# A state-space scan whose decay stays in its PSUM bank

### What is the reference?

```python
delta = softplus(einsum('er,brl->bel', dt_proj_w, dt_lo) + dt_proj_b)
A = -exp(A_log)
def step(state, xs):
    d_t, B_t, C_t, u_t = xs
    dA = exp(d_t[..., None] * A)                                  # decay
    state = state * dA + (d_t * u_t)[..., None] * B_t[:, None, :] # drive
    y_t = einsum('ben,bn->be', state, C_t)
```

### What was edited?

ScalarE writes the decay over the spread delta in the same PSUM bank, and VectorE scans it from there. The ring of six decay buffers in SBUF is dropped, and with it the zeros that GpSimd put into its first columns; ScalarE now clears these two columns in every unit with one more instruction. As the bank is in use until the scan has read it, TensorE waits for the scan of unit n - 2 before it spreads delta of unit n, where it waited for the exponentials of that unit. Delta is spread 2 units ahead, where it was 4, and the exponentials run 2 units ahead, where they were 3. The rule that held back a spread near a change of ScalarE's tables is gone.

```diff
-N_DECAY = 6
-SPREAD_AHEAD = 4
+SPREAD_AHEAD = 2
-HOLD = {1: 1, 2: 1, 3: 2, 4: 1}
 def spread_by(n, windows):
-    late = max(HOLD.get(n - w, 0) for w in windows)
-    return min(n + SPREAD_AHEAD - late, B * UNITS - 1)
+    return min(n + SPREAD_AHEAD, B * UNITS - 1)
-        decay = sb("decay", [P, N_DECAY, 2, L])
-                    pool.memset(decay[:, :, :, 0:1], 0.0).then_inc(zero_col, 1)
                 act.wait_ge(delta_spread, n + 1)
-                if n == 0:
-                    act.wait_ge(zero_col, 1)
-                if n >= N_DECAY:
-                    act.wait_ge(scanned, n - N_DECAY + 1)
                 for half in range(2):
...
-                    last = act.activation(decay[:, n % N_DECAY, half, 1:L], dec_ps[n % 2][:, half, 1:L], ACT.Exp,
+                    act.activation(dec_ps[n % 2][:, half, 1:L], dec_ps[n % 2][:, half, 1:L], ACT.Exp,
                                           scale=a_neg[:, col:col + 1])
-                last.then_inc(decay_ready, 1)
+                act.activation(dec_ps[n % 2][:, :, 0:1], dec_ps[n % 2][:, :, 0:1], ACT.Copy, scale=0.0).then_inc(decay_ready, 1)
                 elif kind == "ahead":
-                    for n in range(SPREAD_AHEAD - 1):
+                    for n in range(SPREAD_AHEAD):
                         decay_of(n)
                 elif kind == "unit":
-                    n = index(*step[1:]) + SPREAD_AHEAD - 1
+                    n = index(*step[1:]) + SPREAD_AHEAD
...
                     dve.tensor_tensor_scan(state[:, n % N_STATE].rearrange("p a t -> p (a t)"),
-                                           decay[:, n % N_DECAY].rearrange("p a t -> p (a t)"),
+                                           dec_ps[n % 2][:].rearrange("p a t -> p (a t)"),
                                            drive[:, n % N_DRIVE].rearrange("p a t -> p (a t)"), 0.0, ALU.mult,
                                            ALU.add).then_inc(scanned, 1)
...
                 if n >= 2:
-                    pe.wait_ge(decay_ready, n - 1)
+                    pe.wait_ge(scanned, n - 1)
                 spread(n, delta_h, dec_ps, delta_spread)
```

More of the change, by code:

```diff
@@ L327, in gated_block @@
         delta_lo_1, du_moved = sem("delta_lo_1"), sem("du_moved")
-        zero_col = sem("zero_col")
         delta_spread, du_spread, decay_ready, drive_ready, scanned, prod_ready, summed = (
```

### What did one profiled run look like?

The page is one execution under the profiler, slowest core; times in us unless marked ns, Lnnn a source line. Parts: engine busy times, 40 slices in busy tenths (PEclk is TensorE's granted clock), DMA queues, the critical chain, the costliest instruction groups (busy, mean ns, idle before and its releaser), DMA issues.

```text
span 281.2 us, 3858 instructions
## 1 busy us (share of the span) xinstructions
PE 211.0 (75%) x1311; PEld 161.1 (57%) x1311; DVE 244.9 (87%) x324; ACT 134.9 (48%) x255; POOL 148.4 (53%) x111
## 2 busy tenths in 40 slices
PE   7896678381938667789466999775649998679996
PEld 6574334250724445668235787654427886459994
DVE  0469999999999999999999999999997999773463
ACT  2557988066362473982913527945311356401310
POOL 8103649895866839918453449865361558400000
PEclk9978575555775957999987999899577999999999
DMA  4790000011000000300000002200000010000001
GB/s 122 220 407 29 0 2 0 0 38 37 2 0 0 0 0 2 76 2 1 0 0 0 2 0 68 47 0 2 0 0 0 0 42 1 2 0 0 21 19 37
DMA packets 6981, 8.31 MB, mean 30 GB/s; under 512 B 1898, under 2 KB 5298, under 8 KB 6962
## 3 DMA queue, kind: packets, MB, share of 16 engines
q1 hardware_dynamic: 6962, 8.07, 9.3%
HBM read 5.44 MB, written 1.05 MB: 23 GB/s over the span
## 4 chain that ended last, share of the span: by engine, by line
DVE 46%; PE 23%; issue 23%; POOL 2%; ACT 2%; DMA 1%; DVEq 1%; SPq 0%; POOLq 0%
DVE state L788 18%; DVE drive L688 8%; PE work L1054 6%; DVE beats L849 5%; PE work L1066 3%; PE work L1079 3%; PE dec_ps L1079 2%; DVE delta_h L382 2%; POOL prod L501 2%; DVE h L841 2%; PE work L979 1%; DMA ctx_sb<-in_ctx_dram 1%; PE drv_ps L1079 1%; PE y_ps L928 1%; PE drv_ps L890 1%
## 5 line engine op out<-in xcount | busy, mean ns | idle before, releaser
L501 POOL TENSOR_TENSOR prod<-state,bc 128x512 f32<-128x512 f32 x64 | 103.0, 1620 | 48.7 <-DVE state L788 43.6
L788 DVE TENSOR_TENSOR_SCAN state<-decay,drive 128x512 f32<-128x512 f32 x64 | 103.2, 1612 | 0.0
L534 ACT ACTIVATE decay<-dec_ps,a_neg 128x255 f32<-128x255 f32 x128 | 51.8, 476 | 55.6 <-PE dec_ps L890 55.3
L890 PE MATMUL drv_ps<-du_h,spread_r 128*128 128x256 f32 x128 | 37.9, 385 | 19.8 <-DVE drive L688 18.0
L890 PEld LDWEIGHTS drv_ps<-du_h,spread_r 128*128 128x128 f32 x128 | 25.5, 242 | 35.1 <-DVE drive L688 30.4
L688 DVE TENSOR_TENSOR drive<-drv_ps,bc 128x512 f32<-128x512 f32 x64 | 43.0, 673 | 0.2
L1054 PE MATMUL work<-xnt_lo,up_hi 128*128 128x256 f32 x120 | 36.1, 301 | 4.2 <-DVE xnt_lo L831 1.8
L890 PE MATMUL dec_ps<-delta_h,spread_r 128*128 128x256 f32 x128 | 30.3, 337 | 6.2 <-issue 4.7
L1054 PE MATMUL work<-xnt_hi,up_lo 128*128 128x256 f32 x120 | 34.3, 286 | 0.0
L1054 PE MATMUL work<-xnt_hi,up_hi 128*128 128x256 f32 x120 | 34.3, 286 | 0.0
L928 PE MATMUL y_ps<-prod,gather 128*32 128x256 f32 x256 | 24.9, 471 | 6.3 <-DVE mixed L802 6.3
(11 more groups left out here) (135 smaller groups left out, 353.6 us busy)
## 6 DMA issues: line engine op xcount, KB each, us to landing
du_h<-du_parts SPq DMA_DIRECT2D x12, 128.0 KB, 2.3
x_sb<-in_x_dram SPq DMA_DIRECT2D x4, 256.0 KB, 5.5
up_raw<-in_L_ffn_w_gate_dram SPq DMA_DIRECT2D x1, 1024.0 KB, 7.8
up_raw<-in_L_ffn_w_up_dram SPq DMA_DIRECT2D x1, 1024.0 KB, 9.6
down_sb<-in_L_ffn_w_down_dram SPq DMA_DIRECT2D x1, 1024.0 KB, 11.6
h<-in_L_xattn_conv_w_dram SPq DMA_DIRECT2D x1, 512.0 KB, 3.9
ctx_sb<-in_ctx_dram SPq DMA_DIRECT2D x4, 128.0 KB, 5.1
out_dram<-x_sb SPq DMA_DIRECT2D x2, 256.0 KB, 2.2
```

Of the source, the lines that this page charges most:

```text
L501: pool.tensor_tensor(prod[:, n % N_PROD], state[:, n % N_STATE], bc[:, b % 2, 1:2].broadcast_to([P, 2, L]), ALU.mult).then_inc(prod_ready, 1)
L534: last = act.activation(decay[:, n % N_DECAY, half, 1:L], dec_ps[n % 2][:, half, 1:L], ACT.Exp, scale=a_neg[:, col:col + 1])
L788: dve.tensor_tensor_scan(state[:, n % N_STATE].rearrange("p a t -> p (a t)"), decay[:, n % N_DECAY].rearrange("p a t -> p (a t)"), drive[: ...
L890: last = pe.matmul(dst[n % 2][:, half], spread_r[:, g % ES], src[:, b % 2, quad // 2, c], start=True, stop=True)
```

### How long did it take before?

| what | value |
|---|---|
| median time of 3 runs | 284.71 us (284.11 to 290.09) |
| span of the profiled execution | 281.2 us |
| mean granted TensorE clock in it | 0.836 |
| VectorE busy | 244.9 us (87%) |
| TensorE matmul busy | 211.0 us (75%) |
| GpSimd busy | 148.4 us (53%) |
| ScalarE busy | 134.9 us (48%) |
| the chain that ended last, by engine | VectorE 46%, TensorE 23%, issue 23% |

### Did it help?

Change in run time: +11.1%.

The median after the change is 317.04 us (315.66 to 317.29, 3 runs) against 284.71 us; the ratio is 1.1105, 95% interval 1.1048 to 1.1162, so 11% slower. The profiled execution took 317.29 us with a span of 315.6 us; the mean granted TensorE clock was 0.778.

A forecast was written before the change was run, and what follows sets the result against it. The prediction took VectorE to bound the kernel where the change acts. From 284.7 us it took off 22 us for shorter scans and added 12 us for late results: 275 us, 265 to 289 in 8 of 10 cases.

The forecast's parts named there:

- The bound: Before scans and drives VectorE idled 0.0 and 0.2 us, so saved scan time or late decays count almost one for one.
- The gain: VectorE's scan with its decay in PSUM is undisturbed by GpSimd: 1612 to about 1270 ns, 64 times, 22 us saved.
- The decay's loop: Refilling a bank after its scan: some 1.9 us against at least 2.6 us on VectorE, so quiet units don't stall.
- The column clear: In the bank's refill, ScalarE's clearing adds at most 0.47 us, the time of one exponential on 255 columns.
- The table changes: Silu stretch keeps ScalarE 5.8 us; two decays cover 4 to 5 us of VectorE: about 2 us lost, three times.
- the last term of the cost: TensorE enters each unit's slot after that unit's scan, so VectorE's same-slot results come late: about 6 us.
- strongest way to a slower kernel: Slots laid out for engines three or four units ahead stall VectorE 0.5 us per unit: 32 us more, 307 us.
- all slower cases together: Chance that the whole kernel gets slower: 0.18, beside 0.24 for within 2% and 0.58 for faster by over 2%.

### Why was the prediction wrong?

The forecast was 275 us with a range of 265 to 289; 317.04 us were measured. Its steps fared differently.

**The bound.** VectorE was taken as the engine that sets the time, because it hardly waited before its scans and drives, so that work saved there or a late result goes into the time almost one for one. That a late result costs its full delay was shown by no run apart from the rest. For saved work the step failed: with the change kept and the spread of delta moved one unit later in TensorE's list, VectorE had 32.7 us less work than before (244.9 to 212.2), yet the time fell by only 6.7 us (285.57 to 278.84). Of the chain that ended last, VectorE had 46% before the change and 30% after it, TensorE 23% and 35%.

**The gain.** The forecast took the scan from 1612 to about 1270 ns with its decay in PSUM, 22 us in all. It took 1212 ns, and 25.6 us were saved. The other 8.2 us of spared work lie in other VectorE instructions, such as three subtractions of 128x512 with both inputs in SBUF, 1689 ns in the mean before and 675 ns after. That GpSimd's reads lengthened these and the scans is argued from this, not shown by a run.

**The decay's loop.** The forecast held that refilling a bank only after its scan fits into quiet units. It does: three units from 126.86 to 131.49 us ran without a wait of VectorE, 1.71 us from scan to scan. The column clear, put at 0.47 us at most, took 145 ns.

**The table changes.** The forecast put the loss by ScalarE's absence in its silu stretches at about 2 us, three times. In none of the three did a scan wait. The scan waited once for long, 6.1 us, at another place, from 36.48 to 41.87 us, where ScalarE loads a table, works for the convolution and the mixer's gate, and loads a table again. So the sum of this term came out by luck. With two units of lead but the old wait, the whole reduction of depth cost 1.1% (288.14 against 285.57 us, ratio 1.0111).

**The step that failed** is the last term of the cost: "TensorE now enters each unit's slot after that unit's scan, so results that VectorE wants in the same slot come late: about 6 us (estimate)". The mechanism was named and mis-sized. The wait alone, put into the kernel before with decays still in SBUF and the spread two units ahead, took 330.55 us; the same kernel with that one wait put back to the exponentials took 288.14 us. So this wait cost 42.4 us there, and it is the main cause of the slowdown. The 6 us had been a guess, without counting which slots hold TensorE's and VectorE's work of the same number. The waits after the change count them: VectorE idled 19.0 us in ten waits for the other spread (none before), 19.0 us in ten waits for the comparison sums (7.0 before), and 9.1 us in five waits for the products of h that the profile ascribes to TensorE (1.4 before). That is 38.7 us more in these three alone. The "strongest way to a slower kernel" in the forecast, 0.5 us of stalls in every unit or 307 us, laid such stalls to slots made for engines three or four units ahead. That came near, but the shorter lead by itself cost 1.1%, all slower cases together were given 0.18, and even 307 us was too small.

The cause is one of order, not of the bank: with the spread moved one unit later in TensorE's list, behind the slot's work, and the scan still in place, the kernel took 278.84 us (ratio to the kernel before 0.9701, 0.9617 to 0.9786). The Trainium skill (PSUM — Partial Sum Buffer, Engine vs sequencer instructions) says that TensorE's matmuls start and complete in program order; the trace agrees, as twelve matmuls of the convolution that needed no scan began at 138.43 us, right behind the spread that had waited 2.46 us for one. ScalarE takes its list in order too: its idle time for the spread of delta rose from 55.3 to 121.6 us, and VectorE now waited 5.7 and 3.6 us for two of ScalarE's results (the softplus and a part of the weights) for which it had not waited before.

A part of what the wait costs is slower matmuls, and how large a part stays open. TensorE's mean granted clock was 0.836 before and 0.778 after, and its 1311 matmuls were busy for 211.0 and 229.6 us. The two kernels that differ in the wait alone show the same, 0.820 and 213.5 us with the old wait, 0.769 and 235.6 us with the new one. So the lower clock came with the wait and is no rival to it. VectorE's idle time in stretches granted 0.5, the level of 1.2 GHz, grew from 2.9 to 41.4 us. One of them ran from 160.8 to 184.6 us (in the 3.3 us before it, TensorE was busy for 0.98 us) and holds a wait of 4.28 us for the comparison sums. Other stalls had the full clock, as the one from 138 to 143 us, in which the products of h followed each other every 0.12 us.

### What carries over to other kernels?

When a buffer is shared by more stages, its release moves to a later event, and the wait for it moves in the list of the engine that refills it: look at what stands behind that wait in the list, not only at whether the refill itself is in time. Count the slots in which the bounding engine and the waiting one meet, and price the lost lead with that count. A number that says how far ahead a step is issued also says where its wait stands, and fewer steps ahead can be faster, as here (1 ahead 278.84 us, 2 ahead 317.04 us).

### What did the runs show of the hardware that was not expected?

The shortest scan of 128x512 with its decay in PSUM took as long as the shortest with both inputs in SBUF (1202 against 1206 ns), and such scans were nearly constant: 1202 to 1224 ns after the change, 1205 to 1225 ns with the spread one unit ahead. The exponential that writes back to PSUM was a little shorter than the one that writes to SBUF (445 against 476 ns in the mean, 128x255), and an instruction on two columns took ScalarE 145 ns.
